# Decoder layer on one core: the two attentions of all batches as two interleaved streams instead of alternating phases

**Profile.** The page is one execution under the profiler, slowest core; times in us unless marked ns, Lnnn a source line. Parts: engine busy times, 40 slices in busy tenths (PEclk is TensorE's granted clock), DMA queues, the critical chain, the costliest instruction groups (busy, mean ns, idle before and its releaser), DMA issues.

```text
span 2603.2 us, 40041 instructions
## 1 busy us (share of the span) xinstructions
PE 1938.9 (74%) x10528; PEld 1274.2 (49%) x10528; DVE 1678.1 (64%) x4091; ACT 1506.9 (58%) x3874; POOL 217.5 (8%) x984
## 2 busy tenths in 40 slices
PE   5666579975675699856666899666665998889986
PEld 2333355543343455533334455433433555677775
DVE  5888844448898444378897344498984443556656
ACT  7888724457888244478886344588881442233332
POOL 1111100001111000011111000111110000000000
PEclk7677789997677899977677899777677999799998
DMA  2000000000000000000000000000000010000000
GB/s 80 8 13 13 8 7 25 29 19 13 8 13 14 2 19 19 27 21 14 7 14 8 14 19 33 15 14 13 7 14 1 22 40 1 1 24 5 19 24 32
DMA packets 18431, 44.16 MB, mean 17 GB/s; under 512 B 1778, under 2 KB 5876, under 8 KB 17908
## 3 DMA queue, kind: packets, MB, share of 16 engines
q1 hardware_dynamic: 18164, 41.44, 4.8%
HBM read 39.33 MB, written 2.10 MB: 16 GB/s over the span
## 4 chain that ended last, share of the span: by engine, by line
issue 36%; PE 34%; DVE 15%; ACT 11%; DVEq 2%; POOL 1%; ACTq 1%; POOLq 0%; DMA 0%; SPq 0%
PE pt L458 6%; PE sc L452 6%; PE o_ps L466 4%; DVE p_sb L972 3%; DVE below L924 3%; PE pt L492 2%; PE proj L441 2%; ACT th_hid L727 2%; PE proj L442 2%; DVE next L935 2%; ACT side L732 2%; PE proj L429 2%; DVE top L916 2%; PE proj L422 2%; PE spare L466 2%
## 5 line engine op out<-in xcount | busy, mean ns | idle before, releaser
L458 PE MATMUL pt<-ident,p_sb 128*128 128x128 f32 x2048 | 350.7, 323 | 231.2 <-DVE p_sb L972 186.1
L458 PEld LDWEIGHTS pt<-ident,p_sb 128*128 128x128 f32 x2048 | 270.5, 164 | 316.0 <-issue 174.4
L727 ACT ACTIVATE th_hid<-s_sb,neg_cut 128x512 bf16<-128x512 f32 x512 | 363.4, 724 | 0.4 <-POOL neg_cut L370 0.3
L1019 DVE TENSOR_REDUCE neg_max<-sc 128x1 f32<-128x512 f32 x256 | 164.4, 684 | 211.4 <-PE sc L452 211.4
L466 PE MATMUL o_ps<-p_T,v_sb 128*64 128x256 f32 x1536 | 283.9, 526 | 3.3 <-ACT p_T L746 3.3
L719 ACT ACTIVATE s_sb<-sc 128x512 f32<-128x512 f32 x256 | 149.0, 586 | 199.1 <-PE sc L452 199.1
L972 DVE SCALAR_TENSOR_TENSOR p_sb<-s_sb,found,e_sb 128x512 f32<-128x512 f32 x256 | 181.5, 749 | 117.1 <-ACT e_sb L741 96.5
L452 PE MATMUL sc<-k_high,q_low 64*128 64x512 f32 x512 | 171.2, 573 | 105.0 <-DVE k_low L896 50.5
L806 ACT ACTIVATE p_sb<-sc,neg_max 128x512 f32<-128x512 f32 x256 | 174.2, 686 | 126.7 <-DVE neg_max L1019 126.7
L746 ACT COPY p_T<-pt 128x512 f32<-128x512 f32 x256 | 138.2, 596 | 112.3 <-PE pt L458 112.3
L916 DVE MAX8 top<-s_sb 128x8 f32<-128x512 f32 x256 | 164.0, 683 | 43.4 <-ACT s_sb L719 43.4
(11 more groups left out here) (163 smaller groups left out, 3939.9 us busy)
## 6 DMA issues: line engine op xcount, KB each, us to landing
w_pair<-w_self SPq DMA_DIRECT2D x32, 384.0 KB, 3.0
w_pair<-w_cross SPq DMA_DIRECT2D x32, 384.0 KB, 2.9
s_sb<-w_gate_up SPq DMA_DIRECT2D x8, 512.0 KB, 4.4
x_T<-xT SPq DMA_DIRECT2D x4, 512.0 KB, 3.5
x<-x SPq DMA_DIRECT2D x4, 512.0 KB, 3.4
s_sb<-w_down SPq DMA_DIRECT2D x8, 256.0 KB, 5.1
out<-moe SPq DMA_DIRECT2D x4, 512.0 KB, 3.4
ctx_T<-ctxT SPq DMA_DIRECT2D x4, 256.0 KB, 3.8
```

What stands on the lines that cost most here:

```text
L458: last = nc.tensor.transpose(bank[:, c * P:(c + 1) * P], probs_tile[:, c * P:(c + 1) * P], ident[:])
L727: ins = nc.scalar.activation(side_unused[:, i, :], s_sb[:, jj, i, :], ACT.Sign, bias=neg_cut[:, jj, c, i:i + 1], scale=1.0, accum_out=side ...
```

**Timings so far.**

- median of 3 runs: 2605.53 us (2603.09 to 2606.21)
- the profiled execution's own time, and its span: 2605.03 us, 2603.2 us
- granted TensorE clock, mean: 0.834
- TensorE busy: 1938.9 us (74%)
- VectorE busy: 1678.1 us (64%)
- ScalarE busy: 1506.9 us (58%)
- GpSimd busy: 217.5 us (8%)
- instructions: 40041

**Task.**

```python
# self-attention
dots = jnp.einsum('bhid,bhjd->bhij', q, k) * scale
topk_vals, _ = jax.lax.top_k(dots, k_top)
thresh = topk_vals[..., -1:]
dots = jnp.where(dots >= thresh, dots, mask_value)
v = jax.nn.relu(v)
attn = jax.nn.softmax(dots, axis=-1)
out = jnp.einsum('bhij,bhjd->bhid', attn, v)
...
# cross-attention
sim = jnp.einsum('bhid,bhjd->bhij', q, k) * SCALE
attn = jax.nn.softmax(sim, axis=-1)
out = jnp.einsum('bhij,bhjd->bhid', attn, v)
...
x = _layernorm(x + _L0_attn_ref(x, ...), axis=-1)
x = _layernorm(x + _L0_xattn_ref(x, ctx_768, ...), axis=-1)
x = _layernorm(x + _L0_ffn_ref(x, ...), axis=-1)
```

**Patch.** The loops over the batches become one straight list of periods. In period p the self-attention works on its group p (with its older groups behind it as before), and the cross-attention on its group p - 25, so both run side by side from period 25 to period 63. There are 64 groups of each; periods 0 to 24 hold self-attention alone, periods 64 to 88 cross-attention alone. Each engine's list of work in a period mixes both streams, which share the two score banks, the two banks for turned tiles and the two projection banks. The output projection is spread over periods, one query tile in each, and a batch's x2 is stored to DRAM and read back at the start of the experts' stage. All copies of turned cross-attention tiles are ScalarE's. In the diff, "..." stands also for waits on semaphores.

```diff
-    LOOPS = 2 * PAIRS // RING
+    GROUPS = 2 * PAIRS
+    NG = B * GROUPS
+    NS = B * PAIRS
+    LAG = 9
+    OUT_RING = PAIRS + 2
+    SHIFT = GROUPS + LAG
+    LAST = NG + SHIFT
...
-        def all_batches(eng, self_phase, cross_phase, finish):
-            self_phase(0, None)
-            with eng.Fori(1, B) as b:
-                cross_phase(b - 1)
-                self_phase(b, lambda j: finish(b - 1, j))
-            cross_phase(B - 1)
...
+        def self_group(p, lag):
+            return p - lag if 0 <= p - lag < NG else None
+        def cross_group(p, lag=0):
+            return p - SHIFT - lag if 0 <= p - SHIFT - lag < NG else None
...
+        def cross_pair(p):
+            c = p - SHIFT
+            return (c + 1) // 2 if c % 2 == 1 and 0 <= (c + 1) // 2 < NS else None
...
+        def out_tile(p):
+            j, b = p % GROUPS, p // GROUPS
+            if 4 <= j < 4 + NT and 0 <= b - 1 < B:
+                return "self", b - 1, j - 4
+            if LAG + 1 <= j < LAG + 1 + NT and 0 <= b - 2 < B:
+                return "cross", b - 2, j - LAG - 1
+            return None
...
+                g = self_group(p, 0)
+                if g is None:
+                    return
+                c = p - SHIFT
+                if half == 0 and g % 2 == 0:
+                    pe.wait_ge(qks_ready, g + 2)
+                after(pe, ss_copied, GT * g + 2 * half)
+                after(pe, px_ready, upto(4 * c + 2 * half, 4 * NG))
+                scores(qs_high, qs_low, ks_high, ks_low, 2 * (g % 2) + half, ss_ready)
+            def cross_scores(p, half):
+                c = cross_group(p)
+                if c is None:
+                    return
+                if half == 0 and c % 2 == 0:
+                    pe.wait_ge(qkx_ready, c + 2)
+                pe.wait_ge(ss_copied, upto(GT * p + 2 + 2 * half, GT * NG))
+                after(pe, px_ready, 4 * c + 2 * half)
+                scores(qx_high, qx_low, kx_high, kx_low, 2 * (c % 2) + half, sx_ready)
+            def turn_self(p, half):
+                g = self_group(p, 3)
+                if g is None:
+                    return
+                steps = upto(2 * (p - SHIFT) + half, 2 * NG)
+                for h in range(2):
+                    pe.wait_ge(ps_ready, GT * g + 2 * half + h + 1)
+                    after(pe, turned_s[h], 2 * g + half)
+                    after(pe, turned_x[h], steps)
+                    transpose_probs(pt[h], ps_sb[:, 2 * half + h, :], pst_ready)
+            def turn_cross(p, step):
+                if not 0 <= step < 2 * NG:
+                    return
+                for h in range(2):
+                    pe.wait_ge(px_ready, 2 * step + h + 1)
+                    pe.wait_ge(turned_s[h], upto(2 * (p - 3) + (step + 1) % 2, 2 * NG))
+                    after(pe, turned_x[h], step)
+                    transpose_probs(pt[h], px_sb[:, 2 * (step % 2) + h, :], pxt_ready)
+            pe.wait_ge(ident_set, 2)
+            pe.wait_ge(consts_set, 4)
+            pe.wait_ge(const_loaded, 5 * 16)
+            for p in range(-1, LAST + GROUPS):
+                c = p - SHIFT
+                old, weigh = self_group(p, 3), self_group(p, 4)
+                if old is not None:
...
                     nc.tensor.matmul(ok_ps, ones_col[:], row_ok[:], start=True, stop=True).then_inc(ok_summed, 1)
...
+                self_scores(p, 0)
+                turn_cross(p, 2 * c - 1)
+                if weigh is not None:
                     for h in range(2):
...
+                    if weigh % 2 == 0:
...
+                    weigh_values(os_ps, vs_sb[:, weigh // 2 % 3], ps_T, weigh % 2).then_inc(pvs_done, 1)
+                n = spread_self(p)
+                if n is not None:
...
+                    spread_inverse(bank_b, invs[:, n % 2]).then_inc(invs_spread, 1)
+                n = spread_cross(p)
+                if n is not None:
...
+                    spread_inverse(bank_a, invx[:, n % 2]).then_inc(invx_spread, 1)
+                cross_scores(p, 0)
+                turn_self(p, 0)
+                m, k = self_pair(p), cross_pair(p)
+                if m is not None:
...
+                    project(bank_a, ws_pair, 0, x_T[:, 0, :], x_T[:, 1, :], P).then_inc(qs_proj, 1)
+                if k is not None:
...
+                    project_v(wx_pair, ctx_T0, ctx_T1, CTX1).then_inc(vx_proj, 1)
+                prev = cross_group(p, 1)
+                if prev is not None:
+                    for h in range(2):
...
+                    if prev % 2 == 0:
...
+                    weigh_values(ox_ps, vx_sb[:, prev // 2 % 2], px_T, prev % 2).then_inc(pvx_done, 1)
+                tile = out_tile(p)
+                if tile is not None:
+                    kind, b, i = tile
...
+                    o_T, wo = (os_T, wo_s) if kind == "self" else (ox_T, wo_x)
+                    for q in range(PAIRS):
+                        last = nc.tensor.matmul(bank_b[:, 0:D], o_T[:, (PAIRS * b + q) % OUT_RING, i * P:(i + 1) * P], wo[:, q, :], start=(q == 0), stop=(q == PAIRS - 1))
+                    last.then_inc(out_ready, 1)
+                self_scores(p, 1)
+                turn_cross(p, 2 * c)
+                b = turning(p)
+                if b is not None:
...
+                    for h in range(2):
...
+                    for q in range(DC):
+                        for i in range(NT):
+                            last = nc.tensor.transpose(pt[q][:, i * P:(i + 1) * P], x1[:, i, q * P:(q + 1) * P], ident[:])
+                    last.then_inc(nt_ready, 1)
...
+                if m is not None:
...
+                    project(bank_b, ws_pair, 1, x_T[:, 0, :], x_T[:, 1, :], P).then_inc(ks_proj, 1)
+                if k is not None:
...
+                    project(bank_b, wx_pair, 1, ctx_T0[:], ctx_T1[:], CTX1).then_inc(kx_proj, 1)
+                cross_scores(p, 1)
+                turn_self(p, 1)
+                if m is not None:
...
+                    project_v(ws_pair, x_T[:, 0], x_T[:, 1], P).then_inc(vs_proj, 1)
+                if k is not None:
...
+                    project(bank_a, wx_pair, 0, x1_T[:, 0, :], x1_T[:, 1, :], P).then_inc(qx_proj, 1)
...
-                if live(first, t, 1):
-                    n = t - 1
-                    dve.wait_ge(pt_ready, g * TP + 2 * n + 2)
-                    dve.wait_ge(pv_done, 2 * g + n // 2 - 1)
-                    nc.vector.tensor_copy(turned(n // 2 % 2, 1, n % 2), pt[1][:].rearrange("p (c t) -> p c t", c=NT)).then_inc(pt_copied[1], 1)
...
+            def exp_cross(step, h):
+                k, pair, at = 2 * (step % 2) + h, step // NT, 2 * (step % NT) + h
+                act.wait_ge(max_ready, 2 * step + h + 1)
+                after(act, pxt_ready, 2 * (step - 2) + h + 1)
+                if step % NT == 0:
+                    after(act, invx_ready, pair - 1)
+                nc.scalar.activation(px_sb[:, k, :], sc[h][:], ACT.Exp, bias=neg_max[:, k:k + 1], scale=1.0,
+                                     accum_out=sumx[:, pair % 2, at:at + 1]).then_inc(px_ready, 1)
...
+            def copy_turned_cross(step):
+                after(act, pvx_done, step // 2)
+                for h in range(2):
+                    act.wait_ge(pxt_ready, 2 * step + h + 1)
+                    nc.scalar.copy(quarter(px_T, h, step % 2), by_chunk(pt[h])).then_inc(turned_x[h], 1)
...
+            for p in range(-1, LAST + GROUPS):
+                c = p - SHIFT
+                new, cut, old, soon = self_group(p, 0), self_group(p, 1), self_group(p, 3), self_group(p, 2)
+                m, k = self_pair(p), cross_pair(p)
+                crossing, before = cross_group(p), cross_group(p, 1)
+                if new is not None:
+                    copy_scores(new, 0)
+                    copy_scores(new, 1)
+                if before is not None:
+                    copy_turned_cross(2 * before + 1)
+                n = self_pair(p - 1)
+                if n is not None:
...
+                    nc.scalar.activation(vs_sb[:, n % 3].rearrange("p c d -> p (c d)"), bank_a[:], ACT.Relu).then_inc(vs_copied, 1)
+                if cut is not None:
+                    count(cut, 0, 0)
+                    count(cut, 0, 1)
+                n = spread_self(p)
+                if n is not None:
...
+                    nc.scalar.copy(invs_wide[:], bank_b[:]).then_inc(invs_copied, 1)
+                n = spread_cross(p)
+                if n is not None:
...
+                    nc.scalar.copy(invx_wide[:], bank_a[:]).then_inc(invx_copied, 1)
+                if cut is not None:
+                    count(cut, 0, 2)
+                    count(cut, 0, 3)
+                if crossing is not None:
+                    exp_cross(2 * crossing, 0)
+                    exp_cross(2 * crossing, 1)
+                if old is not None:
+                    exp_self(old, 2)
+                    exp_self(old, 3)
+                    copy_turned_self(old, 0)
+                    copy_turned_self(old, 1)
```

(165 more changed lines are left out.)

1007 lines of the change are left out of this document (400 added, 607 removed).

**Effect.** The edit saved 8.3% of the run time.

The changed kernel takes 2389.45 us (median of 4 runs, 2387.21 to 2392.59) against 2604.31 us before (4 runs, 2602.96 to 2606.21): ratio 0.9175, interval 0.9159 to 0.9191. That is 215 us less. The forecast was 2300 us in a range of 2190 to 2430.

A forecast was written before the change was run, and what follows sets the result against it. The prediction took ScalarE's 23 us of work as the floor of a shared period, put at 26.5 us; 500 + 1034 + 325 us for the three stages, plus 427 and some 25 less about 10, gave about 2300 us, range 2190 to 2430.

The forecast's parts named there:

- Side by side they should take less than one after the other: Self- and cross-attention: each leaves idle the engines the other needs, so shared periods beat the 34 us per pair of groups.
- A shared period of 26.5 us: Periods holding both attentions: 26.5 us each, ScalarE at about 85%; 39 of them make 1034 us.
- a floor of 23 us of work on ScalarE: Shared periods: ScalarE's work with the moved tile copies, 23.0 us, is the least a period can take; VectorE has 20.8.
- TensorE's share shrinks if its clock rises: Shared periods: TensorE's 22.4 us of busy time per group falls if fewer gaps raise its clock; no size given.
- 25 periods of self-attention alone at 20 us: Opening stage before cross-attention joins: 25 periods at 20 us each, 500 us.
- its last term: Time after the last row maximum: 427 us, plus some 25 for start, late output projection and x2's trip, less about 10.
- 25 periods of cross-attention alone at 13 us: Closing stage after the shared periods: 13 us each rather than 10.3, 325 us in all.
- the order of weighing and turning between steps: Cross-attention alone: the common order puts weighing and turning between two steps, so 13 us a period rather than 10.3.
- 427 us follow, and some 15 more: After the last row maximum: the old 427 us, plus some 25 for start, projection and x2, less about 10 of finishing.
- The way to slower: Shared periods: bank waits couple the streams to about 34 us, cross-attention's periods take 15, total about 2630 us; slower 0.05.

**Why the time fell, and where the forecast missed.**

The kernel before ran, for each of the four batches, a phase of self-attention (16 groups) and then a phase of cross-attention (16 groups). The changed kernel runs both attentions as two streams, one group of each in a period: 25 periods of self-attention alone, 39 shared, 25 of cross-attention alone. It took 2389.5 us where the kernel before took 2604.3; the forecast was 2300. A batch of both attentions took 546.2 us in phases and takes 438.4 in the shared periods. The gain has two parts: the joints between the phases are gone, and part of the cross-attention's work runs in idle time of the other. The forecast named only the second.

**The joints.** At the end of each self-attention phase 91 us passed between the last group's first maximum and the first cross-attention step, where a group takes 18.8; a batch in steady state would have been 467 us, so 79 us lay in joints. With the cross-attention's steps taken out of both kernels, the phases took 1951.3 us and the one stream 1861.8 (one run each): 90 us. Up to the last mask it is 137 us; after it the stream takes 47 us more, in a tail of twelve output tiles. In the changed kernel eight of these tiles run beside cross-attention steps.

**Work side by side.** The cross-attention's steps added 2607.3 - 1951.3 = 656 us to the phases (the kernel before took 2607.3 us in the series of these experiments), 10.2 us a group. To the stream they added some 530 us, 8.3 a group: the changed kernel was not run in that series, and by its ratio to the kernel before, 0.9175, it would take 2392 us in it. That is some 125 us less. Over the 38 groups from 505 to 1533 us they added 6.1 us each (1028 us with them, 795 without); for the 25 that run alone the end moves by 289 us, 11.6 each. So the sharing gains, and the running alone at the end gives some back.

The two parts, 90 and 125, make the whole difference of 215 us; they must, since each kernel stands once on either side of the sum, so this is no proof of the split. The split is uncertain: in phases and alone, a self-attention group took 20.0 us and not 18.8, up to 18 us a batch, and if that is charged to the removal of the cross-attention, the joints are worth less and the sharing more. It also depends on what is charged to the joints. For one batch in stride the steady rates give 79 us of joints and 29 of overlap (467 against 438), the kernels without cross-attention 45 (382 against 337) and 63. The difference is the work of the joints that did not vanish: output tiles and norms now lengthen the periods, by 337 - 16 x 18.8 = 36 us a batch. The first reckoning takes them off the overlap, the second off the joints.

**"Side by side they should take less than one after the other": right, half of the reason.** The comparison was made with 34 us for a pair of groups, which is 2176/64 and holds the joints. Steady groups of both are 18.8 + 10.4 = 29.2 us. Of the 7 us by which a shared period of 27.0 beats 34, 4.9 are joints by this reckoning, and 2.2 are overlap. The forecast never priced a joint.

**"A shared period of 26.5 us": 27.0 measured.** 39 of them took 1054 us against 1034, 20 us more. The size was right; the reason given, a floor of 23 us of work on ScalarE that is then reached at about 85%, is open. ScalarE worked 22.0 us in a period, VectorE 21.3 and TensorE 21.7. With the second head's turned tiles of the cross-attention copied by VectorE, ScalarE worked 21.1 us a period, and the kernel took 2402.9 us, no less. So ScalarE's work alone does not set the period. But VectorE then worked 22.5 us, so a limit by the busiest engine would have given no gain either, and this run does not rule it out. What it shows is that the copies are no better on VectorE: TensorE waited 54 us in 430 for them, up to 7.1 us at a time, though in sum it was idle no longer than before, and its granted clock was 0.88 in place of 0.92. The Trainium skill, "TensorE: Matmul & The Clock Gate", section "Architectural detail: the array is 16× 32×32, not 1× 128×128", calls the queues of ScalarE and VectorE strictly first in, first out. The trace agrees: one such wait, of 4.1 us up to 727.8 us, ends with a copy that VectorE began at 727.0, right behind the search for the threshold in its order. Which chain of waits makes a period 27 us where each engine has only 21 to 22 us of work was not isolated.

**"TensorE's share shrinks if its clock rises": right, by little.** The granted clock was 0.77 while self-attention ran alone (TensorE busy for 61% of the time) and 0.91 in the shared stage (80%), means between its two levels of 1.2 and 2.4 GHz. Without the cross-attention 38 periods held 495 us of TensorE's work, 13.0 each at clock 0.78; a cross-attention group had 9.8 us in the old phases at clock 1.00. That would be 22.8 us, and a shared period holds 21.8 (823 of 1020 us, times 27.0). The same page of the Trainium skill, section "What's actually happening", says that the throttled state is the default and that activity lifts it; the trace agrees in its direction.

**"25 periods of self-attention alone at 20 us": right, with two errors that cancel.** They end at 505 us against 500. They took 19.2 us each; the other 24 us are the start, which the forecast had put into its last term. Its 20 us a period were read in the first batch of the kernel before; over the later batches it is 18.8.

**"25 periods of cross-attention alone at 13 us": the step that missed.** They took 384 us, 15.4 each, against 325; this is 59 of the 89 us by which the forecast was too low. They fall into three stretches. The first five, up to 1668 us, took 108 us in place of 65: the last self-attention groups are still being counted, searched, masked and weighed in them, and the run's only exact search falls there too. The next nine took 143 us in place of 117; seven of them have an output tile, and a tile is 3.7 us of TensorE's work, together about the 26 us that are over. The last eleven, with cross-attention alone in the strict sense, took 133 us against 143, 12.7 from one to the next. So the 13 us were nearly right for the periods that the forecast had in mind; what it left out is what else runs in them.

The reason given for more than the old 10.3, the order of weighing and turning between steps, was not confirmed: with the scores made ahead of the turning in the last 20 of these periods the kernel took 2386.8 us, the same within the spread. The clock is part of it. In the last six periods TensorE was busy for 73.4 us at a granted clock of 0.81, and with the other order for 60.0 us at 0.98 for the same work: 12.2 and 10.0 us a group, where it was 9.8 in the old phases at 1.00. But at 0.98 these periods still took 12.0 us, and the 13 periods before them took 197 us with the other order where they had taken 189. What keeps them above 10.3 stays open.

**"427 us follow, and some 15 more": right in size.** 442 us follow the last row maximum. The 15 us were to hold the start as well, which lies elsewhere; so the late output projection and the trip of x2 to memory took more than the forecast gave them.

**The way to slower did not come.** It needed shared periods of 34 us; they took 27.0.

**What to carry to other kernels.**

Before two phases are woven into one another, price three things apart: the steady rate of each alone, the joint between them (last start of one to first start of the next, less one period), and the steady rate of both together. Here a batch was 467 us of steady work and 79 of joints, and the first number alone would have promised little. Part of a joint is work that only moves: here some 36 us a batch of output tiles and norms came back inside the periods. Count the periods in which a lagging stream runs alone at their own price, with the leader's last groups and the moved work in them: here 25 of 89 periods took 384 us, where their steady rate of 10.3 us gives some 258. And before moving work off the busiest engine, add it to the load of the one that receives it, and ask in whose list it will stand and who waits for it: here VectorE then worked 22.5 us a period where ScalarE had worked 22.0, and nothing was gained.

**What the runs showed of the hardware.**

The value projection of the cross-attention, eight short matmuls (each is two records in the trace), took nearly twice as long as that of the self-attention with as many. In the changed kernel (timeline, TensorE alone):

```profile
829.22 0.39 PE L470 MATMUL bank_a<-ws_pair,x_T 128*128 128x128 f32 x2
829.45 0.39 PE L471 MATMUL bank_a<-ws_pair,x_T 128*128 128x128 f32 x2
829.67 0.39 PE L470 MATMUL bank_a<-ws_pair,x_T 128*128 128x128 f32 x2
...
841.50 0.48 PE L471 MATMUL bank_a<-wx_pair,ctx_T 64*128 64x128 f32 x2
841.91 0.49 PE L470 MATMUL bank_a<-wx_pair,ctx_T 128*128 128x128 f32 x2
842.33 0.48 PE L471 MATMUL bank_a<-wx_pair,ctx_T 64*128 64x128 f32 x2
```

Each row is one matmul. They start 0.22 us apart where all weights have 128 rows, and 0.42 us apart (the first 0.32) where 128 and 64 rows alternate. No run took this apart. The Trainium skill, "TensorEngine Tiling (Array Packing)", section "Key Properties", states that a change of tiling mode drains the engine; these rows would fit with that, but nothing here shows that it is the cause.
